# The columns of the query rows in another order, and their rows of x loaded on their own, in a kernel of cross attention and experts

### What does this kernel compute?

```python
def attention(q, k, v):                       # q: layernorm(x), k = v = ctx_512
    qh = q.reshape(b, s, KVH, G, D).transpose(0, 2, 3, 1, 4)     # KVH 8, G 4, D 8
    kh = k.reshape(b, s, KVH, D).transpose(0, 2, 1, 3)
    vh = v.reshape(b, s, KVH, D).transpose(0, 2, 1, 3)
    attn = softmax(einsum('bkgsd,bktd->bkgst', qh, kh) / sqrt(D), axis=-1)
    out = einsum('bkgst,bktd->bkgsd', attn, vh)
    return out.transpose(0, 3, 1, 2, 4).reshape(b, s, E)

x = x + attention(layernorm(x), ctx_512, ctx_512)
h = layernorm(x).reshape(-1, 256)
rw, sel = top_k(softmax(h @ router_w.T), 4); rw = rw / rw.sum(-1)
for e in range(32):                           # I = 96 hidden features
    w_tok = sum(where(sel == e, rw, 0))
    acc += w_tok * ((silu(h @ gate_w[e].T) * (h @ up_w[e].T)) @ down_w[e].T)
x = x + acc
```

### What was edited?

In `qrow`, the order of the columns of a batch goes from (key head, part, feature, query head of the group) to (quad of key heads, query head of the group, key head in the quad, part, feature). A transpose's 128 columns lay 4 elements apart before; they are now one contiguous run. The host passes a second copy of x, `x_by_group`, with its features in that order. SyncE loads a batch's 128 KB of it into `xn`, and `normalise` then works in place on `xn`; x itself is still loaded, for the statistics and the sum. The first four loads stand among the first loads of the program, the next four between the four first transfers of blank pages, and the others four batches ahead; from the fifth on, each waits until `low_part` of the batch four before it is done.

```diff
@@ -178,7 +178,7 @@
 
         kdiag = scoring[:, 0:nk].rearrange("p (u q j t) -> p u q j t", u=UNROLL, q=NQ, j=QUAD)
         xn = sb("xn", [P, UNROLL, H])
-        qrow = sb("qrow", [P, UNROLL, KVH, 4, D, G], F32R)
+        qrow = sb("qrow", [P, UNROLL, NQ, G, QUAD, 4, D], F32R)
 
         qtmax, qtexp = (scoring[:, n:n + nq].rearrange("p (u q g s) -> p u q g s", u=2, q=NQ, g=G) for n in (nk, nk + nq))
         probs = sb("probs", [P, KVH, G * S])
...
@@ -374,6 +375,13 @@
             def load_x(c):
                 sp.dma_start(x2[:, c * UNROLL:(c + 1) * UNROLL, :], xv[:, c * UNROLL:(c + 1) * UNROLL, :]).then_inc(x_in[c], 16)
 
+            def load_query_rows(b):
+
+                if not b.first:
+                    sp.wait_ge(query_p.sem, query_p.at("low", b.plus(-UNROLL)))
+                alone(sp)
+                sp.dma_start(xn[:, b.slot, :], x_by_group[b.one(), :, :].rearrange("o s h -> (o s) h")).then_inc(xq_in[b.slot], 16)
+
             def diagonal(b):
 
                 n = len(krows_v.names)
@@ -409,35 +417,47 @@
 
             load_keys(0)
             load_x(0)
+            load_query_rows(Idx(0, 0))
             sp.dma_start(cst[:, :], const).then_inc(const_in, 16)
             sp.dma_start(rt[:, :, :], router_t).then_inc(router_in, 16)
             load_x(1)
+            load_query_rows(Idx(0, 1))
             sp.dma_start(ctx[:, :, :], ctx_rows.rearrange("b t c -> t b c")).then_inc(ctx_in, 16)
             load_keys(1)
             sp.wait_ge(zeroed_v, 1)
             diagonal(Idx(0, 0))
+            load_query_rows(Idx(0, 2))
             load_x(2)
             diagonal(Idx(0, 1))
+            load_query_rows(Idx(0, 3))
             load_keys(2)
             diagonal(Idx(0, 2))
             load_x(3)
             diagonal(Idx(0, 3))
             load_keys(3)
             sp.wait_ge(const_in, 16)
-            for n in range(0, FIRST_PAGES, RING):
-                blank(slice(n, n + RING), RING, blank0_in)
+            for k in range(UNROLL):
+                load_query_rows(Idx(0, UNROLL + k))
+                blank(slice(k * RING, (k + 1) * RING), RING, blank0_in)
             for k in range(UNROLL):
                 blank_more(Idx(0, k))
 
             def prepare(b):
+                load_query_rows(b.plus(UNROLL))
                 diagonal(b)
                 blank_more(b)
 
             def prepare_and_load(b):
                 prepare(b)
                 load_weights(b)
+
+            def prepare_last(b):
+                diagonal(b)
+                blank_more(b)
+                load_weights(b)
             steps_of(sp, UNROLL, B - WEIGHT_STEPS, prepare)
-            steps_of(sp, B - WEIGHT_STEPS, B, prepare_and_load)
+            steps_of(sp, B - WEIGHT_STEPS, B - UNROLL, prepare_and_load)
+            steps_of(sp, B - UNROLL, B, prepare_last)
 
 
             sp.wait_ge(scattered, 16 * TOP_K * B)
@@ -498,7 +518,7 @@
             def transpose_q(b, q, done):
 
                 for g in range(G):
-                    src = qrow[:, b.slot, q * QUAD:(q + 1) * QUAD, :, :, g].rearrange("p j n d -> p (j n d)")
+                    src = qrow[:, b.slot, q, g, :, :, :].rearrange("p j n d -> p (j n d)")
                     last = nc.tensor.transpose(qt_ps[q][:, g * S:(g + 1) * S].bitcast(F32R), src, identr[:, :])
                 last.then_inc(done, 1)
 
@@ -745,7 +765,7 @@
             def take_max(b, u):
                 q, g = u // G, u % G
                 dve.wait_ge(max_scores, b.times(KVH, u + 1))
-                nc.vector.reduce_max(qrow[:, b.slot, q * QUAD:(q + 1) * QUAD, 3, 0, g], max_ps[u % 2].rearrange("p (j t) -> p j t", t=S),
+                nc.vector.reduce_max(qrow[:, b.slot, q, g, :, 3, 0], max_ps[u % 2].rearrange("p (j t) -> p j t", t=S),
                                      AX).then_inc(max_taken, 1)
 
             def reciprocals(b, q):
@@ -1034,20 +1054,18 @@
 
                 n = len(norm1_v.names)
                 act.wait_ge(norm1_v.sem, b.turns(n, n))
-                if live(b.plus(-UNROLL)):
-                    alone(act)
-                    act.wait_ge(query_p.sem, query_p.at("low", b.plus(-UNROLL)))
                 alone(act)
-                to = xn[:, b.slot, :].rearrange("p (h d g) -> p h g d", h=KVH, d=D)
-                nc.scalar.activation(to, row_of(x2, b).rearrange("p (h g d) -> p h g d", h=KVH, d=D), ACT.Identity, bias=shift1[:, b.one()],
+                act.wait_ge(xq_in[b.slot], b.turns(16, 16))
+                alone(act)
+                nc.scalar.activation(xn[:, b.slot, :], xn[:, b.slot, :], ACT.Identity, bias=shift1[:, b.one()],
                                      scale=rstd1[:, b.one()]).then_inc(query_a.sem, 1)
 
             def high_part(b):
                 act.wait_ge(query_a.sem, query_a.at("xn", b))
                 if live(b.plus(-UNROLL)):
                     act.wait_ge(qexp_t, b.times(NQ, NQ - NQ * UNROLL))
-                src = xn[:, b.slot, :].rearrange("p (h n) -> p h n", h=KVH).unsqueeze(2).broadcast_to([P, KVH, 2, G * D])
-                nc.scalar.copy(qrow[:, b.slot, :, 0:2, :, :].rearrange("p h n d g -> p h n (d g)"), src).then_inc(query_a.sem, 1)
+                src = xn[:, b.slot, :].rearrange("p (r d) -> p r d", d=D).unsqueeze(2).broadcast_to([P, QH, 2, D])
+                nc.scalar.copy(qrow[:, b.slot, :, :, :, 0:2, :].rearrange("p q g j n d -> p (q g j) n d"), src).then_inc(query_a.sem, 1)
 
             def copy_qmax(b, q):
                 act.wait_ge(qmax_t, b.times(NQ, q + 1))
@@ -1163,7 +1181,7 @@
         @block.gpsimd
         def _(pool):
             nc.gpsimd.memset(neghalf[:, :], -0.5).then_inc(zeroed_p, 1)
-            nc.gpsimd.memset(qrow[:, :, :, 3, :, :].rearrange("p u h d g -> p (u h) (d g)").bitcast(F32), 0.0).then_inc(zeroed_p, 1)
+            nc.gpsimd.memset(qrow[:, :, :, :, :, 3, :].rearrange("p u q g j d -> p (u q g j) d").bitcast(F32), 0.0).then_inc(zeroed_p, 1)
             nc.gpsimd.memset(vals[:, :, :, D].rearrange("p u h -> p (u h)"), 1.0).then_inc(zeroed_p, 1)
             pool.sem_inc(rows_free, 2)
 
@@ -1183,10 +1201,10 @@
 
                 pool.wait_ge(query_a.sem, query_a.at("high", b))
                 alone(pool)
-                heads = xn[:, b.slot, :].rearrange("p (h n) -> p h n", h=KVH)
-                part = [qrow[:, b.slot, :, n, :, :].rearrange("p h d g -> p h (d g)") for n in range(3)]
+                heads = xn[:, b.slot, :].rearrange("p (r d) -> p r d", d=D)
+                part = [qrow[:, b.slot, :, :, :, n, :].rearrange("p q g j d -> p (q g j) d") for n in range(3)]
                 nc.gpsimd.tensor_tensor(part[2], heads, part[0].bitcast(F32), ALU.subtract).then_inc(query_p.sem, 1)
-                nc.gpsimd.memset(qrow[:, b.slot, :, 3, 0, :].bitcast(F32), 0.0).then_inc(query_p.sem, 1)
+                nc.gpsimd.memset(qrow[:, b.slot, :, :, :, 3, 0].rearrange("p q g j -> p (q g j)").bitcast(F32), 0.0).then_inc(query_p.sem, 1)
                 if live(b.plus(-UNROLL)):
                     pool.wait_ge(sums_done, b.times(NQ, NQ - NQ * UNROLL))
                     alone(pool)
@@ -1310,6 +1328,7 @@
     gate, up = (np.asarray(w).transpose(2, 0, 1).reshape(CH, P, E, I) for w in (L0_ffn_gate_w, L0_ffn_up_w))
     arrays = {
         "x_in_dram": x,
+        "x_by_group": np.ascontiguousarray(x.reshape(B, S, NQ, QUAD, G, D).transpose(0, 1, 2, 4, 3, 5)).reshape(B, S, H),
         "ctx_rows": ctx,
         "ctx_k": ctx_k.reshape(P, B * NQ * S),
         "const": constants(),
```

More of the change, by code:

```diff
@@ L149, in pipeline, with xattn_moe @@
         body(Idx(0, k, n))
-def xattn_moe(nc, x, ctx_rows, ctx_k, const, router_t, gate_up, down, out):
+def xattn_moe(nc, x, x_by_group, ctx_rows, ctx_k, const, router_t, gate_up, down, out):
     with ExitStack() as stack:
@@ L231, in xattn_moe @@
         hidt = sb("hidt", [I, 2, 2, P], F32R)
-        res = qrow[:, :, :, :, :, :].rearrange("p u h n d g -> p (u h n d g)").bitcast(F32).rearrange(
+        res = qrow[:, :, :, :, :, :, :].rearrange("p u q g j n d -> p (u q g j n d)").bitcast(F32).rearrange(
             "p (u k h) -> p u k h", u=UNROLL, k=TOP_K)
@@ L256, in xattn_moe @@
         k_in = [sem(f"k_in{c}") for c in chunks]
+        xq_in = [sem(f"xq_in{r}") for r in range(UNROLL)]
         router_in, weights_in = sem("router_in"), sem("weights_in")
```

### Where does the old version spend its time?

The page is one execution under the profiler, slowest core; times in us unless marked ns, Lnnn a source line. Parts: engine busy times, 40 slices in busy tenths (PEclk is TensorE's granted clock), DMA queues, the critical chain, the costliest instruction groups (busy, mean ns, idle before and its releaser), DMA issues.

```text
span 387.8 us, 10685 instructions
## 1 busy us (share of the span) xinstructions
PE 325.8 (84%) x2058; PEld 255.0 (66%) x2059; DVE 280.4 (72%) x1232; ACT 264.3 (68%) x721; POOL 238.4 (61%) x327
## 2 busy tenths in 40 slices
PE   1899999999958999999842919999999999999960
PEld 0676666666626776666421709988889888898860
DVE  6589899889838999999568814444445667777775
ACT  1468888888846988987747105767777666776750
POOL 2523334677773777776677982666676666766770
PEclk9999999999987999999975668999999999999995
DMA  8679941387772787731112045566666768777544
GB/s 239 159 216 343 337 135 51 122 234 238 226 203 90 222 248 232 209 123 43 57 57 99 35 135 154 178 180 179 192 185 205 276 209 285 233 255 221 164 133 163
DMA packets 52356, 70.42 MB, mean 182 GB/s; under 512 B 9683, under 2 KB 42846, under 8 KB 52320
## 3 DMA queue, kind: packets, MB, share of 16 engines
q1 hardware_dynamic: 44688, 52.99, 47.0%
q0 software_dynamic: 7632, 17.07, 12.4%
HBM read 35.80 MB, written 36.18 MB: 186 GB/s over the span
## 4 chain that ended last, share of the span: by engine, by line
PE 45%; issue 17%; POOL 13%; DVE 13%; DMA 7%; ACT 2%; POOLq 1%; DVEq 1%; SPq 0%; ACTq 0%
PE ps L647 14%; POOL slots L1211 7%; PE ps L640 5%; PE ps L527 4%; DMA results<-probs,dest 3%; PE ps L662 3%; PE ps L502 3%; PE ps L652 3%; DVE qrow L748 3%; PE ps L665 3%; PE ps L663 2%; PE ps L550 2%; PE ps L537 2%; POOL x L338 2%; DMA cst<-const 2%
## 5 line engine op out<-in xcount | busy, mean ns | idle before, releaser
L1274 POOL DMA_INDIRECT results<-probs,dest x95 | 96.9, 1020 | 49.8 <-issue 38.5
L748 DVE TENSOR_REDUCE qrow<-ps 128x4 fp32r<-128x512 f32 x128 | 87.6, 686 | 11.6 <-PE ps L527 7.6
L1064 ACT ACTIVATE probs<-ps 128x512 f32<-128x512 f32 x128 | 75.8, 608 | 17.6 <-PE ps L537 16.8
L1211 POOL DMA_INDIRECT slots<-slotrow,pos x64 | 69.3, 1083 | 27.3 <-issue 14.8
L647 PE MATMUL ps<-guw,probs 128*128 x380 | 79.0, 331 | 0.1
L527 PE MATMUL ps<-scoring 128*128 128x512 f32 x128 | 60.2, 470 | 3.6 <-DVE qrow L748 3.1
L647 PEld LDWEIGHTS ps<-guw,probs 128*128 128x128 f32 x380 | 60.6, 194 | 0.5 <-issue 0.5
L985 DVE TENSOR_TENSOR probs<-probs,ps 128x96 f32<-128x96 f32 x95 | 24.1, 254 | 49.3 <-ACT probs L1139 49.0
L537 PE MATMUL ps<-scoring 128*128 128x512 f32 x128 | 51.8, 407 | 0.2
L502 PEld LDWEIGHTS ps<-identr,qrow 128*128 128x128 f32 x256 | 43.1, 202 | 9.3 <-DVE att L764 3.3
L527 PEld LDWEIGHTS ps<-scoring 128*128 128x128 f32 x128 | 24.9, 194 | 33.2 <-DVE qrow L748 22.6
(11 more groups left out here) (123 smaller groups left out, 663.8 us busy)
## 6 DMA issues: line engine op xcount, KB each, us to landing
krows<-slots SPq DMA_DIRECT2D x95, 132.0 KB
slots<-cst SPq DMA_DIRECT2D x16, 528.0 KB, 3.5
qrow<-results SPq DMA_DIRECT2D x15, 512.0 KB, 3.8
guw<-gate_up SPq DMA_DIRECT2D x16, 384.0 KB
slots<-cst SPq DMA_DIRECT2D x4, 1056.0 KB, 11.6
dw<-down SPq DMA_DIRECT2D x8, 384.0 KB
krows<-ctx_k SPq DMA_DIRECT2D x4, 512.0 KB, 4.7
x<-x_in_dram SPq DMA_DIRECT2D x4, 512.0 KB, 5.1
```

Source lines behind the costliest of these rows:

```text
L748: nc.vector.reduce_max(qrow[:, b.slot, q * QUAD:(q + 1) * QUAD, 3, 0, g], max_ps[u % 2].rearrange("p (j t) -> p j t", t=S), AX).then_inc(m ...
L1064: nc.scalar.activation(probs[:, h, :], exp_ps[h % 2], ACT.Exp, scale=SCALE).then_inc(exp_taken, 1)
L1211: nc.gpsimd.indirect_dma_start(slots, bass.IndirectOffsetOnAxis(pos[:, b.slot, k:k + 1], 0), slotrow[:, b.slot, :], None).then_inc(scatter ...
L1274: nc.gpsimd.indirect_dma_start(results, bass.IndirectOffsetOnAxis(dest[:, t.slot:t.slot + 1], 0), yout[:, t.slot, :], None, bounds_check=N ...
```

### How fast was the old version?

| | before |
|---|---|
| median of 3 runs | 387.81 us (387.68 to 388.3) |
| profiled execution: its own time, and its span | 389.68 us, 387.8 us |
| busy share of the span: TensorE, VectorE, ScalarE, GpSimd | 84%, 72%, 68%, 61% |
| mean granted TensorE clock | 0.932 of full speed |
| TensorE transposes of `qrow` (L502) | 256 |
| loads of x, of keys, per transfer (four each) | 512 KB, 5.1 us and 4.7 us from issue to landing |
| HBM read, written | 35.80 MB, 36.18 MB |

### What did the forecast say?

It took TensorE as the fullest engine in the attention half, VectorE and ScalarE following closely. Its terms, 0.5 - 0.25 - 1.25 - 0.5 = -1.5 us, gave 386.3 us, with a range of 383.4 to 388.8 us.

### Faster or slower?

Change in run time: +0.56%.

The changed kernel is slower: 390.2 us against 387.75 us, medians of 18 runs each. The ratio is 1.0056 with a 95% interval of 1.0038 to 1.0073, which is 2.2 us (1.5 to 2.8 us). Runs in a slower state, such as one of 393.94 us after, are left out of the ratios.

What follows compares the result with a forecast made beforehand.

Steps and rivals of the forecast that it cites:

- The rival that it named: Attention half: short-run copy costs ScalarE a net 4 us, diagonal blocks come late; 389.5 us; slower had chance 0.20.
- The copy with short runs: Doubling copy into the rounded rows, in the rival: pays on 512 elements what the strided write paid on 256, 0.25 us twice.
- The late diagonal blocks of keys behind the added loads: Second part of the rival, in the attention half: diagonal blocks come late behind added loads; no separate size given.
- Later loads are asked for turns ahead of their use and hide.: Added query loads after the first 128 KB: requested turns before use, so hidden, with no term in the sum.
- The first 128 KB delay the constants, 0.5 us.: Program start: first added load stands ahead of the constants and costs up to 0.7 us, counted as 0.5 us.
- The normalisation falls from 844 to 594 ns.: ScalarE's normalisation, 16 batches: 0.25 us each, 4.0 us in all; counted 0.25 us at the start plus 1.25 us.
- The weight loads of the transposes gain 10 ns each.: TensorE's transposes: 202 to 192 ns, 256 times, 2.6 us at most; overlapping matmuls, so counted as 0.5 us.
- TensorE's and ScalarE's shorter work comes back with 2.0 us of it (0.25 + 1.25 + 0.5).: Attention half: normalisation returns 0.25 us at the start and 1.25 us later, transposes' weight loads 0.5 us.
- TensorE is the fullest engine: Attention half: TensorE busy 38.94 of 40 us from 20 us on, then 37.63, so other engines' savings return in part.

### Why was the prediction wrong?

It forecast 386.3 us, 1.5 us faster; the change measured 390.2 us against 387.75, a ratio of 1.0056 (1.0038 to 1.0073), 2.2 us slower. The rival that it named, at 389.5 us, had two parts. The copy with short runs, said to pay 0.25 us twice, took 643 ns after 635: that part was wrong. The late diagonal blocks of keys behind the added loads did come, but the sum had no term for them.

**The main cause.** It is the bytes of the added loads, at their places in the one queue that SyncE fills in order: ahead of transfers that the work needs, at a time when the DMA engines are full. With the added loads alone, in the old order of columns, the kernel took 1.0048 (1.0018 to 1.0078) of the time before, 1.9 us more; with the new order of columns alone 1.0002 (0.9977 to 1.0026). With all loads at their places and with their waits, but 8 KB instead of 128 KB each (the normalisation then reads the x that is there anyway), it took 0.9984 (0.9954 to 1.0015). With the whole change, every byte still loaded, but the later eight of the sixteen loads moved behind the diagonal blocks of keys of their turn, and the blocks of batch 4 moved ahead of four blank-page transfers, it took 0.9969 (0.9942 to 0.9996). So the places and waits cost nothing that can be measured without the bytes, nor do the bytes in the other order. One gap is left: the two moves weren't run without the loads, and may gain something by themselves.

How it acts is argued from one place, around 50 us: the diagonal blocks of batch 4 were issued at 45.85 us instead of 41.93, behind the query loads and blank pages, and the one that TensorE waited for landed at 52.83 us. A lead of 1.9 us became a lag of 0.2 us within half a batch. In transfers of 30 to 56 us (before, then after, then with the new order alone: KB each, median us from issue to landing):

```profile
scoring<-krows SPq DMA_DIRECT2D x12, 32.0 KB, 2.2
```

```profile
scoring<-krows SPq DMA_DIRECT2D x8, 32.0 KB, 4.3
```

```profile
scoring<-krows SPq DMA_DIRECT2D x12, 32.0 KB, 3.2
```

The same 32 KB took 4.3 us behind the fuller queue, and 2.2 and 3.2 us without the added loads, so the later issue is the larger part of the delay. That each DMA engine takes up the descriptors of a ring in the order in which they were put there is stated by the Trainium skill, "DMA: Bandwidth & Descriptors", section "Queues, rings and completion order". The late landing fits with that, but no run here shows the order by itself.

What stays open is how the late transfers become 2 us at the end. Moving the blocks of batch 4 alone gave 1.002 (0.9995 to 1.0046), moving the later loads alone 1.001 (0.9983 to 1.0037), though the late landing stayed there. The loads alone cost their 1.9 us in a kernel whose profile has no wait of TensorE on these blocks between 44 and 58 us. And in the profile of the whole change the lag is gone again at 145 us, where it leads by 0.1 us.

**Step by step.**

- *Later loads are asked for turns ahead of their use and hide.* This step failed, and it decided the sign. It put the loads after the first at nothing; the loads alone cost 1.9 us, where the sum had 0.5 us for the first of them. What came late in the trace were the diagonal blocks that stood behind them. The step asked when the new transfer is needed, and not what it keeps waiting. The issues showed the full queue before: eight blank-page transfers took 16.44 us to issue, up to the diagonals at 41.93 us.
- *The first 128 KB delay the constants, 0.5 us.* Right: they land at 8.75 us instead of 8.13, 0.6 us.
- *The normalisation falls from 844 to 594 ns.* Right: 602 ns, the mean of all sixteen, which is 3.9 us of ScalarE.
- *The weight loads of the transposes gain 10 ns each.* Badly sized: they fell by 56 ns, from 202 to 146, or 14.3 us of weight loads in all 256, and the matmuls that go with them fell from 42.1 to 30.2 us busy. I had compared them with weight loads for score products. The transposes of another tile were the right neighbour, and stood in the same view of before:

```profile
L559 PEld LDWEIGHTS ps<-cst,otrans 128*128 128x128 f32 x88 | 10.4, 144 | 1.5
```

  The mechanism has a name in the Trainium skill, "Advanced Engine Details and Errata", section "Memory Cachelines": SBUF has lines of 16 bytes, and reads that go to a new line each time pay a penalty. The old columns lay 4 elements of 4 bytes apart, one line each, and this case's 202 against 146 ns agrees with it.
- *TensorE's and ScalarE's shorter work comes back with 2.0 us of it (0.25 + 1.25 + 0.5).* This failed too, in the other direction from the sizes: TensorE got far more than was counted, and with the new order alone the time was 1.0002 (0.9977 to 1.0026), nothing that can be measured. In the profile of that kernel there is a lead of 3.4 us at 76 us, part of it from a slow start of the profile before, and 0.2 us of it is left at the end of the attention. Two things go with the loss: late in the attention two batches take 20.4 us, as against 20.2 us before, with the chain of waits going through GpSimd's scatters and VectorE; and TensorE ran longer at the lower clock (in 75 to 80 us at 0.66, at 1.00 before). Neither was tried, so the cause of this loss stays open.

With 1.9 us for the loads alone and nothing for the order alone, the two add up to about the 2.2 us of the whole change.

The view that would have warned of both: the chain of waits from 70 us on has GpSimd, VectorE and issue time in it (38.2% issue up to 190 us) and few matmuls, and the DMA share in 30 to 50 us was full already.

```profile
30.00:40.00 10.00, 10.00 (x62) 6.27 (x64) 8.70 (x23) 8.55 (x18) 3.19 (x6) 1.00 1.09 339
40.00:50.00 10.00, 9.74 (x58) 6.24 (x50) 9.28 (x22) 8.42 (x17) 3.24 (x6) 1.00 1.05 323
```

(Windows of before; the last two columns are DMA share and GB/s.) I had read it as "TensorE is the fullest engine", from the busy shares alone.

### What carries over to other kernels?

When a change adds a transfer, ask what stands behind it in its queue and how full the queue is there, not only when its own data are needed: here 2 MB in pieces of 128 KB cost 1.9 us ahead of small transfers that work waited for, and nothing that could be measured once half of the pieces were issued behind those and one batch's small transfers were issued early. When an operation gets shorter, look at who ends its waits in every stretch; here TensorE's operations got 8.7 us shorter in all, and the time did not follow; late in the attention the chain of waits went through other engines. To size a change of access pattern, take the same operation with the plain pattern as the neighbour (a transpose for a transpose), not one of the same shape.

### What the chip showed that was not expected

In the profiles, the kernels in which TensorE works faster ran more at its lower clock level. Taking, for windows of 5 us from 25 to 195 us, 5 us times one minus the granted clock, the two kernels with the strided transposes lose 3.4 us each (before and the loads alone), and the six with the contiguous ones 6.8 to 8.6 us. Matmuls that take 0.40 us at the higher level, 2.4 GHz, take 0.63 us in such a stretch, at the lower, 1.2 GHz. Over all runs it is less clear: the median granted clock was 0.937 or a little more before, 0.9335 with the loads alone, and 0.9285 to 0.9335 in the other six.

Idle time of TensorE stood in front of such stretches, but it doesn't explain them by itself. With the new order alone it was busy for 4.18 us of 70 to 75 us, and with the whole change for 3.58 us of 75 to 80 us; in each case the next 5 us had a mean granted clock of 0.66. Three other kernels with the new order were busy for 4.17 to 4.19 us of 70 to 75 us, and the one with only the later loads moved for 3.52 us of 75 to 80 us, and each of these ran the next 5 us at 1.00. What decides isn't shown here. No run held the clock up, so how much of the lead would have stayed isn't shown either.

Single executions differ by more than the effect: the eight profiled spans go from 385.0 to 388.0 us, and from the first page product on, with the same instructions, the experts took 153.0 to 155.5 us.
